# Cross-attention scores of two key groups in two 64-row halves of the TensorE array, with the two pairs in line

**Trace summary.** How to read it: one execution, slowest core, us unless ns; L and a number is a source line. 1 busy time by engine, 2 the same in 40 slices (tenths; PEclk the granted TensorE clock), 3 DMA queues, 4 the chain that set the end, 5 groups by cost and what they waited for, 6 DMA issues and landing times. The chain is left out here.

```text
span 602.0 us, 8693 instructions; the slowest of 8 cores (584.1 to 602.0 us)
## 1 busy us (share of the span) xinstructions
PE 522.3 (87%) x3161; PEld 357.3 (59%) x3161; DVE 334.2 (56%) x594; ACT 286.6 (48%) x463; POOL 149.9 (25%) x180
## 2 busy tenths in 40 slices
PE   2779898699898867999999999999999697499991
PEld 2777666577666635555565555555565343488880
DVE  2434355443376673887787777887885002233335
ACT  3310554534343120467776777667776582132220
POOL 1230676876556427010001000100000000000005
PEclk9789999999898997999999999999999797699997
DMA  8680364474752617937275464817211200241201
GB/s 188 146 264 4 100 203 135 142 147 124 138 174 80 107 47 125 124 88 143 56 108 103 85 106 85 138 43 140 66 54 37 31 1 1 88 140 52 54 0 54
DMA packets 35080, 59.01 MB, mean 98 GB/s; under 512 B 9929, under 2 KB 20874, under 8 KB 35034
## 3 DMA queue, kind: packets, MB, share of 16 engines
q1 hardware_dynamic: 29418, 48.18, 36.1%
q10 hardware_dynamic: 5616, 10.23, 7.1%
HBM read 49.10 MB, written 9.19 MB: 97 GB/s over the span
## 5 line engine op out<-in xcount | busy, mean ns | idle before, releaser
L1409 ACT ACTIVATE c_prob<-c_ps_st 120x800 f32<-120x800 f32 (+1 forms) x192 | 156.6, 838 | 86.7 <-PE c_ps_st L1319 79.5
L1439 DVE TENSOR_REDUCE c_pmax<-c_ps_mx 128x1 f32<-128x480 f32 (+1 forms) x252 | 150.6, 650 | 33.2 <-PE c_ps_mx L120 32.7
L1333 PE MATMUL c_ps_pv<-c_prob,vaug 120*17 120x400 f32 (+1 forms) x768 | 83.8, 509 | 0.4 <-ACT c_prob L1409 0.4
L967 POOL TENSOR_TENSOR e_cx_l<-e_cx_f,e_cx_h 128x480 fp32r<-128x480 f32 (+1 forms) x48 | 60.7, 1275 | 45.6 <-ACT e_cx_h L738 44.5
L1319 PE MATMUL c_ps_st<-c_qst,kst 128*120 128x400 f32 (+1 forms) x144 | 41.7, 384 | 5.3 <-DMA c_qst<-c_mrest_l 5.2
L1319 PEld LDWEIGHTS c_ps_st<-c_qst,kst 128*120 128x120 f32 (+1 forms) x144 | 23.6, 189 | 31.6 <-issue 13.9
L1319 PE MATMUL c_ps_st<-qst,kst 128*120 128x400 f32 (+1 forms) x144 | 40.4, 362 | 0.0
L1562 POOL CAST gate_h<-c_stage 128x512 fp32r<-128x512 int32 x12 | 7.4, 613 | 124.4 <-DMA c_stage<-gate 124.4
L120 PE MATMUL c_ps_mx<-kst,c_qst 96*128 96x480 f32 (+3 forms) x108 | 37.5, 399 | 0.1
L1801 DVE SCALAR_TENSOR_TENSOR f_hid<-f_ps_u,f_us,f_act_g 128x400 f32<-128x400 f32 x14 | 8.9, 634 | 48.7 <-PE f_ps_u L1731 48.7
L1319 PEld LDWEIGHTS c_ps_st<-qst,kst 128*120 128x120 f32 (+1 forms) x144 | 24.2, 182 | 18.0 <-issue 15.3
(11 more groups left out here) (223 smaller groups left out, 1091.0 us busy)
## 6 DMA issues: line engine op xcount, KB each, us to landing
e_cx_f<-ctxT SPq DMA_DIRECT2D x32, 240.0 KB, 3.5
kst<-kparts_scratch SPq DMA_DIRECT2D x36, 180.5 KB, 6.1
e_cx_f<-ctxT SPq DMA_DIRECT2D x16, 242.0 KB, 3.2
f_stage<-down SPq DMA_DIRECT2D x14, 256.0 KB, 2.6
c_stage<-gate ACTq DMA_DIRECT2D x13, 256.0 KB, 3.6
c_stage<-up ACTq DMA_DIRECT2D x13, 256.0 KB, 2.7
c_stage<-down ACTq DMA_DIRECT2D x13, 256.0 KB, 2.8
e_stage<-wqkv SPq DMA_DIRECT2D x6, 512.0 KB, 8.7
```

What stands on the lines that cost most here:

```text
L967: nc.gpsimd.tensor_tensor(cx_l[:, n % CX, 0:w], cx_f[:, n % CF, 0:w], cx_h[:, n % CX, 0:w].bitcast(F32), ALU.subtract).then_inc(cx_split, 1)
L1333: done = nc.tensor.matmul(ps_pv[32 * c:32 * c + VW, 0:REP * SEQ], vaug[0:KTN[k], b, k, GROUPS * part + c, :], prob[0:KTN[k], s % 2, c, :], ...
L1409: nc.scalar.activation(prob[0:KTN[k], s % 2, 2 * pair:2 * pair + 2, :], ps_st[0:KTN[k], pair, :, 0:REP * SEQ], ACT.Exp).then_inc(exp_done[ ...
L1439: nc.vector.reduce_max(out, scores, AX.X).then_inc(mx_read, 1)
```

**Old kernel.**

- time before, median of 3 runs: 598.25 us (594.66 to 599.97)
- profiled execution, its own time: 603.81 us
- its span on the slowest core (core 1): 602.0 us
- spans of the 8 cores: 584.1 to 602.0 us
- busy PE / PEld / DVE / ACT / POOL: 522.3 / 357.3 / 334.2 / 286.6 / 149.9 us
- TensorE's granted clock, mean of core 1: 0.944
- first and last score matmul of `attend` (L1319): 242.2 and 498.6 us

**Computes.**

```python
q = einsum('bqd,hd->bqh', rmsnorm(x), wq)   # 32 heads, 100 queries
k = einsum('bkd,hd->bkh', ctx, wk)          # 8 key groups, 1444 keys
v = einsum('bkd,hd->bkh', ctx, wv)
k, v = repeat(k, 4, axis=1), repeat(v, 4, axis=1)
scores = einsum('bhqd,bhkd->bhqk', q, k) / sqrt(16)
out = einsum('bhqk,bhkd->bhqd', softmax(scores), v)
x = layernorm(x + einsum('bqh,dh->bqd', out, wo))
```

**Modification.** The two groups of a pair move from rows 0 to 47 and 48 to 95 to rows 0 to 47 and 64 to 111, and each group has its own two rows of maxima right behind it (48, 49 and 112, 113). A transposed-scores matmul contracts 50 rows, from row 0 or row 64, where it contracted 128. The matmuls for the maxima contract all 128 rows, and their query tiles are cut by group (3 tiles of 128 and a rest of 16 columns for each group, where 6 tiles and a rest of 32 ran over both). The scores of pair 1 follow those of pair 0 at once, and the three maxima and the odd jobs come behind them, ahead of the values. Rows of maxima are brought in by 12 transfers for a part instead of 6, query stacks by 12 instead of 9; a slot of queries that is used again gets its rows of maxima zeroed by two small transfers, and the third key slot is filled with ones entirely, before its load.

```diff
--- before.py
+++ after.py
@@ -53,16 +53,19 @@
 
 
 
-COLS = 2 * REP * SEQ
-FULL, REST = divmod(COLS, P)
+ROW = 64
+GCOLS = REP * SEQ
+COLS = 2 * GCOLS
+GFULL, GREST = divmod(GCOLS, P)
+FULL, REST = 2 * GFULL, 2 * GREST
 PER_PAIR = FULL * UNITS + 1
 MAXIMA = PAIRS * PER_PAIR
 UR = CTX // UNITS + 1
 R0 = [0, UR, CTX - UR]
 REST_COLS = (2 * UNITS - 1) * REST
-MROW_DMAS = 2 * (PAIRS + 1)
+MROW_DMAS = 2 * 2 * (PAIRS + 1)
 KST_DMAS = 2 * TERMS
-QST_DMAS = 2 * TERMS + TERMS
+QST_DMAS = 2 * 2 * TERMS
 
 
 def triple(nc, out, lhs, rhs):
@@ -79,7 +82,7 @@
 
     for group in range(2):
         for r, kind in enumerate((0, 0, 1)):
-            at = STACK * group + HD * r
+            at = ROW * group + HD * r
             src = kparts[kind].rearrange("(h a g d) k -> h g d a k", h=HALVES, a=PAIRS, g=2)
             queue.dma_start(keys[at:at + HD].bitcast(F32), src[part, group]).then_inc(loaded, 16)
 
@@ -88,22 +91,24 @@
 
     for group in range(2):
         for r, kind in enumerate((0, 1, 0)):
-            at = STACK * group + HD * r
+            at = ROW * group + HD * r
             src = qparts[kind, b].rearrange("a (g d i) t -> g d a (i t)", g=2, i=REP)[group]
-            cols = slice(group * REP * SEQ, (group + 1) * REP * SEQ)
-            queue.dma_start(queries[at:at + HD, :, cols].bitcast(F32), src).then_inc(loaded, 16)
-            if group == 1:
-                rest = rest_queries[at:at + HD, :, (UNITS - 1) * REST:UNITS * REST].bitcast(F32)
-                queue.dma_start(rest, src[:, :, REP * SEQ - REST:REP * SEQ]).then_inc(loaded, 16)
+            queue.dma_start(queries[at:at + HD, :, group * GCOLS:(group + 1) * GCOLS].bitcast(F32), src).then_inc(loaded, 16)
+            first = (UNITS - 1) * REST + group * GREST
+            rest = rest_queries[at:at + HD, :, first:first + GREST].bitcast(F32)
+            queue.dma_start(rest, src[:, :, GFULL * P:GCOLS]).then_inc(loaded, 16)
 
 
 def load_maxima_rows(queue, queries, part, high, low, loaded):
 
     for r, (rows, rest) in enumerate((high, low)):
-        to = queries[2 * STACK + r:2 * STACK + r + 1, part * PAIRS:(part + 1) * PAIRS, :].bitcast(F32)
-        for a in range(PAIRS):
-            queue.dma_start(to[:, a, 0:FULL * P], rows[a * FULL:(a + 1) * FULL, :].bitcast(F32)).then_inc(loaded, 16)
-        queue.dma_start(to[:, :, FULL * P:COLS], rest[:, :].bitcast(F32)).then_inc(loaded, 16)
+        for group in range(2):
+            at = ROW * group + STACK + r
+            to = queries[at:at + 1, part * PAIRS:(part + 1) * PAIRS, group * GCOLS:(group + 1) * GCOLS].bitcast(F32)
+            for a in range(PAIRS):
+                first = a * FULL + group * GFULL
+                queue.dma_start(to[:, a, 0:GFULL * P], rows[first:first + GFULL, :].bitcast(F32)).then_inc(loaded, 16)
+            queue.dma_start(to[:, :, GFULL * P:GCOLS], rest[:, group * GREST:(group + 1) * GREST].bitcast(F32)).then_inc(loaded, 16)
 
 
 def maximum(n):
@@ -117,7 +122,8 @@
 def scores_to_reduce(nc, out, queries, rest_queries, keys, tile, unit):
 
     if tile < FULL:
-        return nc.tensor.matmul(out[:, 0:UN[unit]], queries[:, tile * P:(tile + 1) * P], keys[:, U0[unit]:U0[unit] + UN[unit]],
+        at = tile // GFULL * GCOLS + tile % GFULL * P
+        return nc.tensor.matmul(out[:, 0:UN[unit]], queries[:, at:at + P], keys[:, U0[unit]:U0[unit] + UN[unit]],
                                 start=True, stop=True)
 
     for unit in range(UNITS):
@@ -1206,6 +1212,8 @@
 
                     for i in range(PAIRS):
                         sp.wait_ge(st_full[i], KT * (h - SLOTS + 1))
+                elif h > 1:
+                    sp.wait_ge(k_ones[h], 1)
                 load_key_stacks(nc.sync, kst[h % SLOTS], kparts[b], part, kst_in[h % SLOTS])
 
             def load_queries(b):
@@ -1217,6 +1225,12 @@
 
                     for i in range(PAIRS):
                         sp.wait_ge(st_full[i], KT * HALVES * (b - QB + 1))
+                if b >= QB:
+
+                    for group in range(2):
+                        at = ROW * group + STACK
+                        nc.sync.dma_start(qst[b % QB][at:at + 2].bitcast(F32), qst[b % QB][at + 2:at + 4].bitcast(F32)
+                                          ).then_inc(qst_in[b % QB], 16)
                 load_query_stacks(nc.sync, qst[b % QB], qrest[b % QB], qparts, b, qst_in[b % QB])
 
             def load_maxima(h):
@@ -1280,15 +1294,14 @@
                 b, part = divmod(h, HALVES)
                 if n % MAXIMA == 0:
                     if b > 0:
-                        pe.wait_ge(qst_in[b % QB], 16 * QST_DMAS * loads(b, QB))
+                        pe.wait_ge(qst_in[b % QB], 16 * (QST_DMAS * loads(b, QB) + 2 * (b >= QB)))
                     pe.wait_ge(kst_in[h % SLOTS], 16 * KST_DMAS * loads(h, SLOTS))
                 bank = to_bank(("max", n))
                 if n % MAXIMA == 0 and h < SLOTS:
                     pe.wait_ge(k_ones[h], 1)
 
-                rows = slice(0, P if b < QB else 2 * STACK)
                 at = part * PAIRS + pair
-                scores_to_reduce(nc, ps_mx[:, bank, :], qst[b % QB][rows, at, :], qrest[b % QB][rows, at, :], kst[h % SLOTS][rows, pair, :],
+                scores_to_reduce(nc, ps_mx[:, bank, :], qst[b % QB][:, at, :], qrest[b % QB][:, at, :], kst[h % SLOTS][:, pair, :],
                                  tile, unit).then_inc(mx_full, 1)
 
             def features(m):
@@ -1316,8 +1329,9 @@
                 if s > 0:
                     pe.wait_ge(exp_done[pair], s)
                 for group in range(2):
-                    done = nc.tensor.matmul(ps_st[0:KTN[k], pair, group, 0:REP * SEQ], kst[h % SLOTS][:, pair, K0[k]:K0[k] + KTN[k]],
-                                            qst[h // HALVES % QB][:, h % HALVES * PAIRS + pair, group * REP * SEQ:(group + 1) * REP * SEQ],
+                    rows = slice(ROW * group, ROW * group + STACK + 2)
+                    done = nc.tensor.matmul(ps_st[0:KTN[k], pair, group, 0:GCOLS], kst[h % SLOTS][rows, pair, K0[k]:K0[k] + KTN[k]],
+                                            qst[h // HALVES % QB][rows, h % HALVES * PAIRS + pair, group * GCOLS:(group + 1) * GCOLS],
                                             start=True, stop=True)
                 done.then_inc(st_full[pair], 1)
 
@@ -1379,11 +1393,8 @@
                 parts = step_work(s) if s < STEPS else [[]] * 4
                 if s < STEPS:
                     scores(s, 0)
-                for kind, at in parts[0] + parts[1]:
-                    fill[kind](at)
-                if s < STEPS:
                     scores(s, 1)
-                for kind, at in parts[2]:
+                for kind, at in parts[0] + parts[1] + parts[2]:
                     fill[kind](at)
                 if s > 0:
                     values(s - 1)
@@ -1545,7 +1556,7 @@
             nc.gpsimd.memset(eps[:, :], EPS).then_inc(const_done, 1)
             pool.wait_ge(const_done, 3)
             for slot in range(2, SLOTS):
-                nc.gpsimd.memset(kst[slot][2 * STACK:P].bitcast(F32), 1.0).then_inc(k_ones[slot], 1)
+                nc.gpsimd.memset(kst[slot][:, :, :].bitcast(F32), 1.0).then_inc(k_ones[slot], 1)
                 pool.wait_ge(k_ones[slot], 1)
             for b in range(1, QB):
                 nc.gpsimd.memset(qrest[b][:, :, :].bitcast(F32), 0.0).then_inc(q_zeroed[b], 1)
```

**Predicted.** TensorE, busy 49.81 of 50 us, was taken as the bound: 0.36 us saved less 0.15 us a step over about 79 steps gave 17 us; less 4 us left 12 to 13 us, so 586 us, range 573 to 603.

**Outcome.** The kernel now needs 1.9% more time.

The kernel after takes 608.45 us (median, 606.57 to 612.81) against 599.11 us of the kernel before (median of 4 runs, the 3 of the table in front and one more): a ratio of 1.0187, with a 95% interval of 1.0153 to 1.0221. That is slower by 1.9%, where 586 us was forecast.

A forecast was written before the change was run, and what follows sets the result against it.

The forecast's parts named there:

- 17 us from shorter steps: Cross-attention steps with maxima: net 0.21 us saved a step, over about 79 of the 96 steps bound by TensorE.
- the two halves of the array would stream side by side: Score matmuls: the two groups of a pair overlap in separate rows of the array, saving 0.36 us a step.
- The way to the other side that the prediction named: Scores: row halves don't overlap, only the 0.15 us switch and some waits remain; near 612 us; slower by over 1%: 0.18.
- The price of one more change of the array's form: Each step: one added switch from half height to full height, taken as 0.15 us.
- The net gain of a step: Each step: 0.36 us saved on scores less 0.15 us for the added switch, net 0.21 us.
- The number of steps that gain: Cross-attention: about 79 of the 96 steps have maxima and are bound by TensorE, 17 us together.
- 4 us for both: Given back: steps with an odd job wait for VectorE, and further maxima-row transfers may delay the first step; 4 us together.

**Why the prediction was wrong.**

The forecast was a gain of 12 us, 17 us from shorter steps less 4 us for waits and further transfers. The kernel lost 9 us. The main cause is the chain that brings in the maxima rows: it has 12 transfers for a part instead of 6, SyncE issues them one after the other, about 0.7 us from one to the next, and this takes 8.2 us where it took 4.4. It holds back the cross-attention by 3.8 us at its start, and inside it the scores of four parts wait for their rows; the steps at these waits and the last 16 took 6.4 us more than before. With the maxima done one step earlier and nothing else changed, the stage fell by 8.3 us, 7.5 of them in these steps, and the kernel was level with the one before (ratio 1.0008 instead of 1.0187). Beside it, measured against the forecast, the shorter steps gave 7.5 us instead of 17, and the new order took 3.9 us back.

- **That the two halves of the array would stream side by side was right.** Four score matmuls of a step cost 0.56 us by starts, at half height, and 0.82 to 0.84 us at full height. The way to the other side that the prediction named, halves that don't overlap, ended near 612 us; the measured 608 us lie near that by chance, for its mechanism didn't occur. The page "TensorEngine Tiling (Array Packing)" of the Trainium skill says, under Key Properties, that tiles operate independently; this trace agrees, with four score matmuls in the 0.63 us that two took before.
- **The price of one more change of the array's form was about right.** The net gain of a step was put at 0.21 us; plain steps (three maxima and nothing else between scores and values) went from 2.37 to 2.20 us, 0.17 us. With the old order kept, which adds two more changes to a step, plain steps took 2.59 us: 0.2 us for each change. The same page says, in the same section, that changing the tiling mode drains the engine; no row here shows a drain as such, and whether the 0.2 us are one stays open.
- **The number of steps that gain was wrong.** All 79 steps with maxima were taken to be bound by TensorE and to have one more change of form, from one stretch of 50 us in which TensorE was 99.6% busy. Only 53 gained, 7.5 us in all. The first six steps counted have a fourth group of maxima behind the values and so two more changes of form, which cost what the halves save: such a step took 2.59 us before and 2.63 after, with 0.17 us saved on the scores and 0.10 lost on the maxima ahead of the values and again on those behind them. The 14 steps with a turn of maxima, outputs or tokens (transposes that need a bank) lost 3.9 us: the turn takes the last of three banks, the next maxima wait until VectorE has read the first ones, and the scores of pair 1, which used to fill that wait, now stand ahead of it. The order alone, put into the kernel before, cost 5.1 us of the stage and made it slower by 1.2%.
- **The "4 us for both" was the step that failed most.** It put one sum on the waits for banks and on the further transfers, and 14 us came of it: 3.9 us for the waits for banks and the order, 3.8 us for the transfers at the start of the stage, and 6.4 us in the steps at the waits for maxima rows and the last 16. The prediction had the number of transfers (12 for 6) but no price for the issue of one, and so didn't see that the chain gets 4 us longer, nor that it runs against a lead counted in steps, which the shorter steps make shorter in time.
- **The loss comes from the two together.** The 12 transfers in the kernel before, with steps of 2.37 us, left one wait of 1.3 us and cost 0.5%. In the kernel after with its scores at full height again the waits shrank to one as well, of 2.1 us, but the steps were longer, and the kernel took 608.8 us, no less than after. The faster steps bring the starts of parts forward to where the rows haven't come yet.
- **Time at the lower clock came with the waits.** On core 4, behind the wait of 1.66 us at step 48, the granted clock was at its lower level (1.2 GHz), as the first view below shows, and the values of that step took 1.54 us instead of 0.87 us. All eight cores after were at that level for 10 to 21 us between the first and the last score matmul (median 10.2 us), where seven of eight before were never there. But not every wait brought it: none was seen in the kernel before with 12 transfers alone, nor in the kernel after with its scores at full height, whose waits were 1.3 and 2.1 us. What the clock cost apart from the waits was not measured.

The busy time of core 4 after in two short stretches (the length, then PE, PEld, DVE, ACT and POOL, granted clock, DMA share, GB/s), and TensorE's timeline across them:

```profile
377.00:379.00 2.00, 1.61 (x9) 1.07 (x9) 0.53 (x1) 1.12 (x2) 0.00 (x0) 1.00 1.15 147
379.00:382.00 3.00, 3.00 (x15) 0.90 (x14) 1.25 (x3) 1.42 (x3) 0.00 (x0) 0.51 1.03 123
```

```profile
374.87 0.87 PE L1347 MATMUL c_ps_pv<-c_prob,vaug 120*17 120x400 f32 x8
377.39 0.63 PE L1333 MATMUL c_ps_st<-qst,kst 50*121 50x400 f32 x4 [1.66 <-DMA qst<-c_mrest_l]
...
379.32 1.54 PE L1347 MATMUL c_ps_pv<-c_prob,vaug 120*17 120x400 f32 x8
380.78 1.02 PE L1333 MATMUL c_ps_st<-qst,kst 50*121 50x400 f32 x4
```

The chain that ends in this wait stands in SyncE's queue on the same core: 12 issues, the first at 366.71 and the last ending at 374.78, while steps 44 to 47 ran on.

```profile
366.71 1.38 SPq L110 DMA_DIRECT2D qst<-c_mrow_h  x2
...
374.19 0.59 SPq L111 DMA_DIRECT2D qst<-c_mrest_l  x1
```

The rows have come 2.6 us after the last issue ends, and the scores start. What stays open is the remainder: the parts named here add up to the 3.1 us of the stage and the 3.8 us of its start, while the timed runs differ by some 2 us more. About 1 us of it stands behind the cross-attention: from the last score matmul to the end of the span it took 104.1 us after and 103.0 before (medians over the cores), for a reason that no run looked for. Nor was the kernel after run with fewer transfers, so that their share is known through the longer lead, and not by taking them away.

**What to carry to other kernels.**

A change of layout that splits one small transfer into two is priced by the queue that issues it: count the issues in the chain, multiply by what one takes in the trace, and hold the sum against the lead that the schedule gives it. A lead counted in steps shrinks in time when the steps get faster, so look again at each transfer that only just arrives. And before a gain per step is multiplied, sort the steps by what sets their pace: here a fifth of them gained nothing or lost, 14 because TensorE waited for VectorE to free a bank and six because they had one change of form more than the rest.

**What the runs showed of the hardware.**

Two matmuls with 50 rows each, one from row 0 and one from row 64, ran side by side at 400 columns: the scores of a step went from 0.82 us to 0.56 us. A change between half and full height cost 0.2 us on TensorE (plain steps of 2.59 us with two more changes than those of 2.20). The issue of one small transfer between two places in SBUF took SyncE 0.59 us for 0.1 KB and 0.65 to 0.81 us for 1.5 KB, and the issues of one chain followed each other: 12 took 8.2 us. After one wait of TensorE of 1.66 us, with matmuls running again, the granted clock stood at 0.51 from 379 to 382 us and at 0.50 from 382 to 384, and it was 1.00 again from 386 to 388 us.
